# The last tiles of the second expert mixture: whole tiles against half and whole ones

### What does this kernel compute?

```python
# x: 8 batches of 512 tokens of 128; 16 heads of 64; 8 experts of width 512, 2 per token
def ffn(x, Wr, br, W1, b1, W2, b2):
    weights, top_idx, mask = _router(x, Wr, br, top_k=2)   # softmax over the two best experts
    out = jnp.zeros_like(x)
    for e in range(8):
        h = jax.nn.relu(jnp.einsum('bsd,dh->bsh', x, W1[e]) + b1[e])
        y = jnp.einsum('bsh,hd->bsd', h, W2[e]) + b2[e]
        out = out + y * (weights[:, :, e] * mask[:, :, e])[:, :, None]
    return out
x = x + 0.5 * ffn(layernorm(x), ...)      # the first mixture
x = x + attention(layernorm(x), ...)      # causal
x = x + 0.5 * ffn(layernorm(x), ...)      # the second mixture
```

### What was edited?

The last 18 whole tiles become 19: six halves, six wholes, one half, four wholes, two halves. The third table gets facts of both kinds, by a longer chain of small VectorE steps, and is written after tile 15 instead of 14. Loads in this part go round five buffers instead of three. The 0/1 products are gone; all tiles are scattered. Batches 0 to 2 are fetched once 33 tiles are scattered, 3 and 4 once 35, and 5 to 7 once all 40 are. The fetches are issued behind the load of the last tile instead of between the loads of the last ones.

```diff
+    SURE = full_tiles(BATCH - 1)                                        # 21
+    UNITS_LEFT1 = (TOP * TOKENS - SURE * TS + EXPERTS * (P - 1)) // P   # 29
+    HALVES_LEFT1 = EXPERTS + 1 if (UNITS_LEFT1 - EXPERTS) % 2 else EXPERTS
+    WHOLES_LEFT1 = (UNITS_LEFT1 - HALVES_LEFT1) // 2
...
+    LAST_KINDS1 = [1] * GROUP0 + [0] * GROUP0 + [1] * GROUP1 + [0] * (WHOLES_LEFT1 - GROUP0) + [1] * (HALVES_LEFT1 - GROUP0 - GROUP1)
+    HALVES1 = [0] * SURE + LAST_KINDS1
+    NTS[1] = len(HALVES1)
...
     def half(f, n):
-        return f == 0 and HALVES[n] == 1
+        return (HALVES, HALVES1)[f][n] == 1
...
     def ring_slot(c):
-        return c % RING[0] if c < NTS[0] else (c - NTS[0]) % RING[1]
+        if c < NTS[0]:
+            return c % RING[0]
+        n = c - NTS[0]
+        return n % RING[1] if n < SURE else (n - SURE) % RING[0]
...
     def done_after(b):
-        return max(TABLES[1][-1][0] + EXPERTS, (TOP * (b + 1) * SEQ + EXPERTS * (TS - 1)) // TS)
-
-    DIRECT = NTS[1] - 2
-    assert done_after(BATCH - 2) <= DIRECT
+        n = most_begun_by(b)
+        if n > min(HALVES_LEFT1, WHOLES_LEFT1):
+            return NTS[1]
+        return SURE + 1 + max([k for k in range(LAST1) if LAST_KINDS1[k] == kind][n - 1] for kind in range(2))
...
-    FETCH_AT, COMBINE_AT = 34, 34
+    COMBINE_AT = NTS[1] - 3
...
                 if b == 0 or done_after(b) > done_after(b - 1):
                     for j in range(YRING):
-                        sp.wait_ge(y_put[j], R * stored(last_in_place(j, min(done_after(b), DIRECT))))
+                        sp.wait_ge(y_put[j], put_by(last_in_place(j, done_after(b))))
                 for k in range(TOP):
                     sp.dma_start(ye[b][k], batch_rows(y_rows, k * BATCH + b)).then_inc(ye_loaded[b], 16)
 
             for n in range(RING[1], NTS[1]):
                 load_tile(1, n)
-                if n >= FETCH_AT:
-                    fetch_results(n - FETCH_AT)
-            for b in range(NTS[1] - FETCH_AT, BATCH):
+            for b in range(BATCH):
                 fetch_results(b)
...
-                for r in range(R):
+                for r in range(1 if half(1, n) else R):
                     pool.indirect_dma_start(
                         out=y_rows[:, :], out_offset=bass.IndirectOffsetOnAxis(ap=y_tok[n % YRING][:, r:r + 1], axis=0),
                         in_=y_sb[n % YRING][:, r, :], in_offset=None).then_inc(y_put[n % YRING], 16)
...
                     if f == 1 and n == 12:
-                        finish(compare_tiles(2, AUX))
+                        finish(compare_last(AUX))
                     if f == 1 and n == 13:
-                        finish(order_tiles(2, AUX[:, P:]))
+                        work = order_last(AUX[:, P:])
                     if f == 1 and n == 14:
+                        finish(work)
+                    if f == 1 and n == 15:
                         finish(write_second(2, AUX[:, 2 * P:]))
...
             def combine(b):
-                if b == BATCH - 1:
-                    dve.wait_ge(direct_ps, 1)
-                    link(dve.tensor_tensor(batch_of(b), batch_of(b), AUX.rearrange("p (t d) -> p t d", t=QT), ALU.add))
-                    yield
                 for k in range(TOP):
...
                 down(f, NTS[f] - 1)
-                if f == 1:
-                    for n in range(DIRECT, NTS[1]):
-                        add_directly(n)
```

More of the change, by code:

```diff
@@ L82, in macaron_block_kernel, with most_begun_by @@
     LANDED = {0: 2, EARLY: SEEN[0], **{EARLY + whole_by(b - 1): b for b in SEEN[1:]}, EARLY + ORDERED: BATCH}
+    SURE = full_tiles(BATCH - 1)
+    UNITS_LEFT1 = (TOP * TOKENS - SURE * TS + EXPERTS * (P - 1)) // P
+    HALVES_LEFT1 = EXPERTS + 1 if (UNITS_LEFT1 - EXPERTS) % 2 else EXPERTS
+    WHOLES_LEFT1 = (UNITS_LEFT1 - HALVES_LEFT1) // 2
+    def most_begun_by(b):
+        if b + 1 >= BATCH - 1:
+            return EXPERTS + WHOLES_LEFT1
+        behind_it = BATCH - 2 - b
+        unfinished = max(n for n in range(EXPERTS + 1)
+                         if n * (TS - 2) + min((EXPERTS - n) * SEQ, TOP * SEQ) * behind_it >= TOP * SEQ * behind_it)
+        return max(unfinished, (TOP * (b + 1) * SEQ + EXPERTS * (TS - 1)) // TS - SURE)
+    GROUP0, GROUP1 = most_begun_by(2), most_begun_by(4) - most_begun_by(2)
+    LAST_KINDS1 = [1] * GROUP0 + [0] * GROUP0 + [1] * GROUP1 + [0] * (WHOLES_LEFT1 - GROUP0) + [1] * (HALVES_LEFT1 - GROUP0 - GROUP1)
+    HALVES1 = [0] * SURE + LAST_KINDS1
+    NTS[1] = len(HALVES1)
+    LAST1 = len(LAST_KINDS1)
+    assert LAST_KINDS1.count(1) == HALVES_LEFT1 and LAST_KINDS1.count(0) == WHOLES_LEFT1
     def half(f, n):
-        return f == 0 and HALVES[n] == 1
+        return (HALVES, HALVES1)[f][n] == 1
     def halved(c):
-        return c < NTS[0] and HALVES[c] == 1
+        return half(0, c) if c < NTS[0] else half(1, c - NTS[0])
     def side(f, n):
@@ L106, in splits @@
     def splits(c):
-        return sum(not half(0, n) for n in range(min(c, NTS[0]))) + max(0, c - NTS[0])
+        return sum(not halved(b) for b in range(c))
     UNITS = [(0, range(0, 2)), (0, range(2, 5)), (0, range(5, BATCH)), *((1, range(b, b + 1)) for b in range(BATCH))]
@@ L121, in done_after, with put_by @@
     def done_after(b):
-        return max(TABLES[1][-1][0] + EXPERTS, (TOP * (b + 1) * SEQ + EXPERTS * (TS - 1)) // TS)
-    DIRECT = NTS[1] - 2
-    assert done_after(BATCH - 2) <= DIRECT
+        n = most_begun_by(b)
+        if n > min(HALVES_LEFT1, WHOLES_LEFT1):
+            return NTS[1]
+        return SURE + 1 + max([k for k in range(LAST1) if LAST_KINDS1[k] == kind][n - 1] for kind in range(2))
+    def put_by(n):
+        return 16 * sum(1 if half(1, m) else R for m in range(n % YRING, n + 1, YRING))
     RING, YRING = [5, 3], 12
@@ L215, in macaron_block_kernel @@
         assert HIDDEN == SEQ
-        last_token = inv_bc[0].rearrange("p q t -> p (q t)")
-        holds = [[half_of[i].rearrange("p t d -> p (t d)") for i in range(2)] for half_of in (xa, xc)]
         w1_raw += [inv_bc[i].rearrange("p q t -> p (q t)") for i in range(2)]
@@ L310, in macaron_block_kernel @@
         hits = sb("hits", [P, 3, NTS[1]])
+        full_no1 = sb("full_no1", [P, LAST1])
+        half_no1 = sb("half_no1", [P, LAST1])
+        halved_hits = sb("halved_hits", [P, 2, 3, LAST1])
+        last_facts = sb("last_facts", [P, 3, 3])
+        end_facts = sb("end_facts", [P, 2, 3])
         row_f = sb("row_f", [P, NTS[0]])
@@ L333, in macaron_block_kernel @@
         share = sb("share", [P, R])
-        token = sb("token", [P, R])
         gate = [sb(f"gate_r{i}", [P, R]) for i in range(4)]
@@ L398, in macaron_block_kernel @@
         b2_ready = sem("b2_ready")
-        rows_zeroed = sem("rows_zeroed")
         last_numbered = sem("last_numbered")
-        hold_ready = sem("hold_ready")
-        direct_ps = sem("direct_ps")
         w1_hi_ready = sem("w1_hi_ready")
@@ L593, in load_tile @@
                     sp.wait_ge(w1_lo_ready, splits(before + 1))
+                if f == 1 and ring_slot(c) >= RING[1]:
+                    sp.wait_ge(z_ready, STEPS)
                 sp.dma_start(w1_raw[ring_slot(c)], w_1[bass.ds(e, 1), :, :].rearrange("o d n -> (o d) n")).then_inc(w1_loaded[ring_slot(c)], 16)
@@ L639, in _ @@
                 store_tile(n)
-            for k in range(TOP):
-                sp.dma_start(batch_rows(y_rows, k * BATCH + BATCH - 1),
-                             causal[:, 0:P].rearrange("p (o d) -> p o d", o=1).broadcast_to([P, QT, D])).then_inc(rows_zeroed, 16)
             for i in range(STEPS):
@@ L808, in _ @@
                         fetch(b, t, k, tiles)
+            for row, kind in ((full_no1, 0), (half_no1, 1)):
+                pool.memset(row[:, :], -1000.0).then_inc(last_numbered, 1)
+                pool.wait_ge(last_numbered, 1 + 2 * kind)
+                for n0 in range(LAST1):
+                    if LAST_KINDS1[n0] == kind and (n0 == 0 or LAST_KINDS1[n0 - 1] != kind):
+                        n1 = next((n for n in range(n0, LAST1) if LAST_KINDS1[n] != kind), LAST1)
+                        ins = pool.iota(row[:, n0:n1], pattern=[[1, n1 - n0]], base=LAST_KINDS1[:n0].count(kind), channel_multiplier=0,
+                                        allow_small_or_imprecise_dtypes=True)
+                ins.then_inc(last_numbered, 1)
             for i in range(STEPS):
@@ L837, in _ @@
                 put(U1 + 6, j % TOP, j // TOP, x_put[6])
-            pool.wait_ge(rows_zeroed, 16 * TOP)
-            for n in range(DIRECT):
+            for n in range(NTS[1]):
                 put_results(n)
[L841 to L844, removed]
                 if n == LAST_PUT_AT:
@@ L1272, in seek_tiles @@
                 yield
-                step = mark(dve.scalar_tensor_tensor(out=there[:, :], in0=facts[:, 2:3], scalar=1.0 if last else float(TS), in1=todo[:, :],
+                if last:
+                    yield from kinds_left()
+                    return
```

(112 more changed lines are left out.)

### What did one profiled run look like?

The page is one execution under the profiler, slowest core; times in us unless marked ns, Lnnn a source line. Parts: engine busy times, 40 slices in busy tenths (PEclk is TensorE's granted clock), DMA queues, the critical chain, the costliest instruction groups (busy, mean ns, idle before and its releaser), DMA issues.

```text
span 1032.9 us, 24471 instructions
## 1 busy us (share of the span) xinstructions
PE 967.3 (94%) x7675; PEld 815.4 (79%) x7675; DVE 791.7 (77%) x3077; ACT 719.3 (70%) x2044; POOL 282.5 (27%) x326
## 2 busy tenths in 40 slices
PE   7488899989999999999999999999999997988996
PEld 7477899967877878777777877777787776977996
DVE  7645798868788789789789879879788877644657
ACT  3356567668777787877868777777878674856874
POOL 5455500241120012222221312301100213465553
PEclk9998999999999999999999999999999999989999
DMA  9355556321121022122122112111111133445567
GB/s 254 120 157 188 180 161 189 114 59 45 27 46 40 22 43 38 44 38 45 42 42 44 40 43 47 38 41 34 43 23 38 43 85 109 138 125 169 147 198 219
DMA packets 93695, 90.83 MB, mean 88 GB/s; under 512 B 30272, under 2 KB 69344, under 8 KB 93568
## 3 DMA queue, kind: packets, MB, share of 16 engines
q1 hardware_dynamic: 80496, 68.65, 24.0%
q0 software_dynamic: 8512, 18.50, 7.1%
q10 hardware_dynamic: 4560, 2.12, 0.7%
HBM read 64.75 MB, written 24.48 MB: 86 GB/s over the span
## 4 chain that ended last, share of the span: by engine, by line
PE 76%; DVE 10%; issue 6%; ACT 4%; another core or an unknown queue 3%; DMA 1%; SPq 0%; ACTq 0%; DVEq 0%
PE psum L2288 14%; PE psum L2277 14%; PE psum L2234 12%; PE psum L2126 7%; PE psum L2296 7%; PE psum L2079 6%; PE psum L2077 6%; PE psum L2078 6%; PE psum L2099 1%; DVE y_sb L1623 1%; PE psum L2089 1%; ACT arena L922 1%; ACT arena L979 1%; DVE xs L1786 1%
## 5 line engine op out<-in xcount | busy, mean ns | idle before, releaser
L979 ACT ACTIVATE arena<-arena,neg_max 128x512 f32<-128x512 f32 (+3 forms) x512 | 281.5, 558 | 1.6 <-issue 1.6
L1742 DVE CUSTOM_DVE_ANT_0 arena<-psum,causal 128x512 f32<-128x512 f32 (+3 forms) x512 | 217.0, 481 | 3.0 <-PE psum L2234 3.0
L987 ACT ACTIVATE arena<-psum 128x512 f32<-128x512 f32 x192 | 103.7, 598 | 153.4 <-PE psum L2277 151.4
L2126 PE MATMUL psum<-w_sb,arena 128*128 x1192 | 154.8, 282 | 11.0 <-issue 6.8
L922 ACT ACTIVATE arena<-psum,b_t 128x256 f32<-128x256 f32 (+1 forms) x332 | 125.3, 456 | 55.1 <-PE psum L2079 23.2
L2277 PE MATMUL psum<-ident,arena 128*128 128x128 f32 x1280 | 156.0, 275 | 3.4 <-ACT arena L987 2.5
L2126 PEld LDWEIGHTS psum<-w_sb,arena 128*128 128x128 f32 x1192 | 145.9, 197 | 14.0 <-issue 13.9
L2288 PE MATMUL psum<-arena 128*64 128x512 f32 (+3 forms) x1024 | 152.0, 439 | 0.7 <-DVE arena L1755 0.7
L2277 PEld LDWEIGHTS psum<-ident,arena 128*128 128x128 f32 x1280 | 141.8, 142 | 9.4 <-ACT arena L987 5.2
L741 POOL DMA_INDIRECT arena<-y_tiles,y_at x64 | 60.9, 951 | 297.4 <-PE psum L2234 209.2
L2288 PEld LDWEIGHTS psum<-arena 128*64 128x64 f32 x1024 | 68.0, 136 | 83.9 <-issue 74.0
(11 more groups left out here) (311 smaller groups left out, 1943.8 us busy)
## 6 DMA issues: line engine op xcount, KB each, us to landing
w_raw<-in_L_ffn_W_dram SPq DMA_DIRECT2D x66, 256.0 KB
arena<-inv_dram SPq DMA_DIRECT2D x128, 128.0 KB, 3.1
xg<-x_slots SPq DMA_DIRECT2D x55, 144.0 KB
arena<-in_L_ffn_W_dram SPq DMA_DIRECT2D x17, 256.0 KB
arena<-y_rows SPq DMA_DIRECT2D x16, 256.0 KB, 3.6
y_tiles<-y_sb SPq DMA_DIRECT2D x27, 128.0 KB
x_slots<-blank SPq DMA_DIRECT2D x18, 144.0 KB
out_dram<-xs ACTq DMA_DIRECT2D x8, 256.0 KB, 2.6
```

Of the source, the lines that this page charges most:

```text
L979: ins = act.activation(prob_tile(i, h, t), prob_tile(i, h, t), ACT.Exp, scale=-1.0, bias=neg_max[i % 2][:, h, t:t + 1], accum_out=row_sum[ ...
L987: act.activation(four_turned(g), turned_bank(i, g), ACT.Copy).then_inc(pt_act, 1)
L1742: ins = dve.tensor_tensor_reduce(out=prob_tile(i, h, t), in0=score_tile(t, h), in1=causal[:, SEQ - (t + 1) * P:SEQ], scale=-1.0, scalar=-2 ...
L2126: ins = pe.matmul(Y_BANKS[side(f, n)][:, r * D:(r + 1) * D], h_t[side(f, n)][:, k, r * P:(r + 1) * P], w2_sb[:, bass.ds(e * (CHUNKS * D) + ...
```

### What were the times without the change?

| what | value |
| --- | --- |
| time, median of 3 runs (range) | 1031.3 us (1030.77 to 1035.11) |
| the profiled execution: its own time, its span | 1034.7 us, 1032.9 us |
| granted TensorE clock, mean of the span | 0.986 of full speed |
| busy: TensorE, VectorE, ScalarE, GpSimd | 967.3, 791.7, 719.3, 282.5 us |
| GpSimd scatter of 128 results (L750) | 74 times, 973 ns mean |
| fetch of 256 KB of results (L653) | 16 times, 3.6 us to landing (median) |
| store of a batch of the output, 256 KB | 8 times, 2.6 us to landing (median) |
| DMA, from 1003 to 1033 us | 236 GB/s mean |

### What was expected?

It took TensorE to bound the second mixture, with whole tiles 3.44 us apart. 1031.3 - 8.1 (laps) - 1.5 (idle gaps) + 4.7 (tail) = 1026.4, rounded up to 1026.8 us for small new waits; range 1021.5 to 1032.0.

### Did it help?

The kernel needs nearly the same time, 0.32% more.

| | before | changed |
| --- | --- | --- |
| median (30 runs each) | 1034.35 us | 1037.92 us |
| range | 1029.99 to 1039.02 us | 1033.25 to 1042.52 us |
| span of the profiled execution | 1032.9 us | 1036.5 us |
| granted TensorE clock, mean of that span | 0.986 | 0.983 |
| TensorE busy | 967.3 us | 952.3 us |

The ratio is 1.0032, with a 95% interval of 1.0019 to 1.0044: the change costs about 3.3 us (3.6 us between the medians). TensorE is busy 15 us less, and yet the kernel is slower. A repetition in another session gave 1.0034 (1.0016 to 1.0053).

A forecast was written before the change was run, and what follows sets the result against it.

The forecast's parts named there:

- The tail: After the last down product: scale, scatter, six fetches, adds, store take about 15.1 us instead of 10.4, costing 4.7 us more.
- the six fetches: Batches 5 to 7, fetched behind the last scatter: 3.6 us to land, about 3 us more for six of 256 KB.
- The adds and the store: At the very end, behind the fetches: two adds of 0.7 us and a store of 0.4 + 2.6 us.
- The tiles: Last eighteen whole tiles of the second mixture, replaced by wholes and halves: 8.1 us gained, plus 1.5 us from idle gaps.
- the laps: Second mixture's last tiles: 61.9 us at 3.44 us per whole become 53.8 us with halves at 2.15 us, gaining 8.1 us.
- idle gaps: Between whole tiles: the longer ring of load buffers should remove some idle time, allowed 1.5 us.
- The later third table: Written one tile later, but its waiting loads are held there by eight blanking DMAs anyway, so nothing was counted.
- The prediction's way to a slower kernel: Later third table holds first half tiles one lap, 3.4 us; six fetches land 3 us later: about 1033 us.

### Why was the prediction wrong?

The prediction was 1026.8 us with a range of 1021.5 to 1032.0, 0.4% faster than the 1031.3 us that three runs of the kernel before had shown. Measured was 0.32% slower (1.0019 to 1.0044), 1037.92 us against 1034.35. The median of 30 runs of that kernel is 3.0 us above the one of those three, so of the 11.1 us between 1026.8 and 1037.92 that much is the starting value and 8.1 us the change.

**The main cause.** Scattering the last results to DRAM and fetching three batches behind the last scatter made the stretch from the last down product to the end 8.0 us longer (10.4 to 18.4 us), and this is more than the half tiles saved ahead of it (6.7 us). Put on the kernel before with all its whole tiles, this tail alone cost a ratio of 1.0082 (1.0046 to 1.0119), 8.4 us, with 19.0 us from the last down product to the end. Against that 1.0082 the half tiles took back about 0.5%, to 1.0032. With the old tail put back behind the half tiles (the last two tiles' results again put on their rows by products with 0/1 matrices, batches 5 and 6 fetched early and with other rows), the ratio was 0.9979 (0.9958 to 1.0000).

**The tail: 4.7 us predicted, 8.0 measured.** This is the step that failed most. The prediction named the right parts of the new tail: scale, scatter, land, fetch, add, store. It sized two groups of them too small.

- From the end of the last down product until the last scatter has landed it counted 4.1 us; it was 1024.19 - 1018.08 = 6.1 us. The landing was not the reason: 2.40 us from the scatter's start, against the 3 us that issue and landing were given. The result was ready 1.4 us after the product's end and not 0.6, as VectorE first did an add of 0.68 us for another batch. The larger part was GpSimd's queue: the last scatter began 2.3 us after its result was ready, where 0.5 us had been allowed. The last six scatters started 1.3 to 1.8 us apart, each 1.0 to 1.5 us of work and a pause of 0.3 us; the results of the last two whole tiles came late (VectorE stood still for 2.39 us before 1013.43), and the short half tiles followed closely. How much of the queue each of these made was not tried.
- For the six fetches it counted 6.6 us; from 1024.19 to 1032.32 they took 8.1 us. The last of them took 5.34 us and not the median of 3.6 us of the kernel before; six of them and a store were under way together.
- The adds and the store were right: 4.4 us counted, 4.2 us measured.

The Trainium skill, in "DMA: Bandwidth & Descriptors", section "Anatomy of one DMA — SWDGE (gpsimd) path", gives a DMA that GpSimd issues a fixed cost of about 2.0 us, most of it the receipt from the memory. The traces come near for the whole of such a scatter (2.24 to 2.48 us from its start) where the profile's DMA share was 0.85 or less; at a share of 1.03 and 1.14 it took 5.4 and 5.7 us.

**The tiles: 9.6 us predicted (8.1 from the laps, 1.5 from idle gaps), 6.7 measured.** The mechanism of the laps was right, that of the gaps was not. A whole tile's lap is 3.43 us as before, and half tiles' laps were 1.89, 2.14, 3.06 and 2.29 us against an estimate of 2.15. The longest one has ScalarE standing still for 1.83 us in it. The 1.5 us for fewer idle gaps did not come, TensorE's gaps grew: over this stretch it was busy 9.2 us less and idle 2.5 us more (5.0 us against 2.5). The largest gap, 1.56 us ahead of the down product at 994.52, ended with ScalarE's activations and not with a load. Over all traces TensorE was idle 1.3 to 2.5 us there with whole tiles and 2.8 to 5.1 us with half ones. The length of the stretch differed by 71.1 - 64.8 = 6.3 us on the mean.

**The later third table: nothing predicted, +2.7 us in this pair.** The prediction counted nothing for the table that tells the last tiles their rows, as the loads behind it are held by eight DMAs that blank rows of the sorted input. That holds in the trace: the table is written by 930.4, the loads of tile 21, the first tile from this table, begin at 940.19, behind VectorE's split of tile 18 (939.34), and TensorE waited 4.15 us for rows that are loaded behind the blanking (3.89 us before). But tile 21 did start later. TensorE was 1.6 us late already at the tile whose transpose stood at 934.28 before and at 935.91 after; from 926 to 936 its granted clock was 0.83, against 1.00 before. The eight blanking DMAs took 6.93 us to issue instead of 4.78. Among eight traces the stretch from the last output projection to tile 21 was 86.4 to 88.9 us with whole tiles and 87.5 to 90.5 us with half ones, 1.9 us more on the mean, so that this much of it may be the change and the rest scatter. What causes it was not tried and stays open.

**The sum.** +3.3 us in the tail, 2.9 us less gained at the tiles and 2.7 us at tile 21's start make 8.9 us. Less the 0.4 us that the start of this execution was earlier, that leads from the predicted -4.9 us to the measured +3.6 us of the spans. The prediction's way to a slower kernel (a half tile's start one lap late and fetches 3 us later than counted, 1033 us) named two of these three terms, but its range ended at 1032.0 us, below its own 1033. It gave a change within 0.5% the chance of 0.50, and 0.32% lies there; that is no merit of the sum, which had all three terms too favourable.

**What the new tail is made of.** With whole tiles, scattering everything and fetching batch 7 alone last lengthened the tail by 5.5 us; fetching batches 5 and 6 last as well added 3.1 us in the traces, while the times (1.0070 and 1.0082) don't tell the two apart. With half tiles, leaving the four fetches of batches 5 and 6 out took the tail from 18.4 to 14.8 us and the time from 1.0034 to 0.9990 of the kernel before. But issuing them before the last scatter left it at 17.5 us, since the scatter then took 5.38 us to land instead of 2.40. Where the old tail was put back the same slow landing was seen (5.65 us for the scatter ahead of batch 7's fetch), but the tail of 15.5 us and not 10.4 has a larger part in that scatter's start: 1.0 us behind the end of the last down product, where it was 2.8 us ahead of it with whole tiles. So in these traces the fetches cost time on either side of the last scatter, and the shorter last tiles hid less of the chain.

### What carries over to other kernels?

Products that put the last results straight on their rows look like waste in TensorE's busy time, but here they kept a chain of queue, scatter, fetch and add off the end; by the trace they were worth 5.5 us for 3.9 us of TensorE that nothing else needed. Before such a bypass is removed for fewer or smaller tiles, sum the chain that takes its place link by link. Count the issuing engine's backlog at its own pace (here 1.3 to 1.8 us a scatter), and the last of several transfers by the load of all of them, not by the median of one. And a bypass over the last two tiles hides only as much as those tiles last: make them shorter and it hides less.

A fetch that is moved ahead of the critical scatter is not free: here the fetches behind it were done 3.9 us sooner, and the scatter landed 3.0 us later beside the others.

### What did the runs show of the hardware?

- A scatter of 128 rows of 512 B took the longer from its start on GpSimd to its landing, but for one near tie, the more the DMA engines moved meanwhile: 2.24 us at 83 GB/s (DMA share 0.28), 2.37 and 2.40 us at 189 and 182, 2.48 us at 238, 2.75 us at 259 (share 0.87), and 5.38 and 5.65 us at 321 and 350 GB/s (shares 1.03 and 1.14).
- Of six fetches of 256 KB issued 0.5 us apart the first took 2.9 us and the last 5.3 to 6.0 us; the second of two took 3.4 to 4.1 us.
- In the changed kernel VectorE and ScalarE both stood still for 2.3 to 2.4 us at 1011 to 1013.4 us, with a cause that the profile calls remote. All eight traces show a stop of VectorE of 2.1 to 2.6 us among their last tiles (in the kernel before 2.54 us, until 1021.71), and each began between 0.1 us before and 2.2 us after the start of a packet on a DMA queue that the profile calls instruction. No run here tells whether one has to do with the other.
